# Columns two images ahead, second statistics read two steps later, block matrices spread by GpSimd

### What is the reference?

```python
def reference(x, cls_tok, ...):
    h = _L0_tok_ref(x, ...)            # dwt2 three times, bands weighted by softmax(flat @ Wd + bd), idwt2 back
    h = concatenate([broadcast(cls_tok), h], axis=1)       # 257 rows of 256 per image
    h = h + attn(layernorm(h), R)      # softmax(x R x^T + causal mask) x
    h = h + ffn(layernorm(h), ...)     # eight experts take their 1028 best rows each
    return h
def ffn(x, ...):
    scores = (tanh(x @ gate_w.T) + 1) / 2
    vals, idx = top_k(scores.T, k)     # k = 32 * 257 / 8 = 1028
    y = layernorm(x[idx], ln_gamma, ln_beta)
    o = (gelu(y @ fc1^T + b1) @ fc2^T + b2) * vals
    return x.at[idx].add(o)
```

### What was edited?

Six edits together. The pipeline's lag is 5, so there are 37 steps. GpSimd splits the columns of image t+2 in step t instead of t+1, and starts with two images. The block matrices of image t+1 are spread by GpSimd instead of VectorE. The statistics of `H1` go into the table of step t+2 instead of t+1, so that the second layernorm of an image comes one step later, and `H1` has four buffers instead of two. VectorE takes the scores' maxima ahead of the sum `H1` instead of behind it. In the search three of the four outputs of Sign go to PSUM banks and one to `jk`, instead of four tiles of their own.

```diff
-        sgn = [sb(f"sgn{i}", [P, NT], BF16) for i in range(4)]
+        sgn = [bank[0][:, 0:NT], bank[6][:, 0:NT], bank[7][:, 0:NT], jk[:, :]]
-        H1 = [sb(f"H1{i}", [P, NH, D]) for i in range(2)]
+        H1 = [sb(f"H1{i}", [P, NH, D]) for i in range(4)]
-        LAG = 4
+        LAG = 5
+        def spread_blocks(ops, m):
+            blocks = OB[:, bass.ds(m.n, 1), :].rearrange("p b (g k) -> p (b g) k", k=CG)
+            wide = [P, LEAF, P // CG, CG]
+            return ops.tensor_tensor(OP[m.p].rearrange("p g (r k) -> p g r k", k=CG),
+                                     blocks.unsqueeze(2).to_broadcast(wide),
+                                     cst("blocks").rearrange("p (r k) -> p r k", k=CG).unsqueeze(1).to_broadcast(wide),
+                                     ALU.mult)
-        def steps(eng, emit):
+        def steps(eng, emit, ahead=1):
             def images(i, k, bounded):
                 return [Step(i, k)] + [Step(i, k + d) if not bounded or 0 <= k + d < NB else None
-                                       for d in range(1, -LAG - 1, -1)]
+                                       for d in (ahead, *range(0, -LAG - 1, -1))]
...
         @block.gpsimd
-            def emit(t, nxt, _a, b, _c, d, m):
+            def operators(m):
+                after(po, "z_done", m.n - 1)
+                apart(po)
+                spread_blocks(g, m).then_inc(s["wide"], 1)
+            def emit(t, nxt, _a, b, _c, d, e, m):
                 st = ST[t.p]
...
-                if m:
-                    po.wait_ge(s["u"], m.n + 1)
+                if e:
+                    po.wait_ge(s["u"], e.n + 1)
                     apart(po)
-                    g.tensor_copy(TUG[:, bass.ds(m.n, 1), :, :]..., U[m.p][:, :, D:DG])
+                    g.tensor_copy(TUG[:, bass.ds(e.n, 1), :, :]..., U[e.p][:, :, D:DG])
...
                 if m:
                     po.wait_ge(s["st1"], m.n + 1)
+                after(po, "base", t.n - LAG - 1)
...
                 g.tensor_scalar(O1[t.p][:, :], st[:, 10:12], 1.0, None, ALU.add).then_inc(s["nrm"], 1)
+                g.tensor_copy(TST[:, bass.ds(t.n, 1), :]..., st[:, :]).then_inc(s["tab"], 1)
+                if not isinstance(t.n, int) or t.n < NB - 1:
+                    operators(t.plus(1))
                 if nxt:
                     columns(nxt)
-                g.tensor_copy(TST[:, bass.ds(t.n, 1), :]..., st[:, :]).then_inc(s["tab"], 1)
...
             columns(Step(0, 0))
+            columns(Step(0, 1))
+            po.wait_ge(s["w8"], 1)
+            operators(Step(0, 0))
             po.wait_ge(s["st_set"], 2)
-            steps(po, emit)
+            steps(po, emit, 2)
...
         @block.vector
-            dve.wait_ge(s["w8"], 1)
-            operators(Step(0, 0))
...
-                if nxt:
-                    operators(nxt)
                 if d:
                     dve.wait_ge(s["pexp"], d.n + 1)
-                    after(dve, "tab", t.n)
-                    v.reciprocal(ST[1 - t.p][:, 14:16], rsm[d.p][:, :]).then_inc(s["rv"], 1)
+                    dve.wait_ge(s["tab"], t.n + 1)
+                    v.reciprocal(st[:, 14:16], rsm[d.p][:, :]).then_inc(s["rv"], 1)
...
-                    after(dve, "base", d.n - 1)
-                    ...                       # H1 = U * 1/sum + hc, ahead of the maxima
                 if c:
                     ...                       # nmax
+                if d:
+                    after(dve, "base", d.n - 3)
+                    dve.wait_ge(s["u"], d.n + 1)
+                    dve.wait_ge(s["rv"], d.n + 1)
+                    for h in range(NH):
+                        last = v.scalar_tensor_tensor(out=H1[d.r][:, h, :], in0=U[d.p][:, h, 0:D],
+                                                      scalar=st[:, 14 + h:15 + h], in1=hc[d.r][:, h, :], ...)
+                    last.then_inc(s["h1"], 1)
                 if d:
                     ...                       # bn_stats of H1
-                        last = v.bn_aggr(ST[1 - t.p][:, 4 + 2 * h:6 + 2 * h], bn1[:, h, :])
+                        last = v.bn_aggr(st[:, 4 + 2 * h:6 + 2 * h], bn1[:, h, :])
```

More of the change, by code:

```diff
@@ L214, in build_program @@
         TEG = sb("TEG", [P, NB, NH, NE])
-        TST = sb("TST", [P, NB + 4, 16])
+        TST = sb("TST", [P, NB + 5, 16])
         LM = sb("LM", [CG * NJ, NB, CG])
@@ L277, in __init__, with plus @@
                 self.i, self.k = i, k
+            def plus(self, d):
+                return Step(self.i, self.k + d)
             def back(self, d):
                 return Step(self.i, self.k - d)
+        def spread_blocks(ops, m):
[5 more added lines that the diff above has]
+                                     ALU.mult)
         HEAD, TAIL = 8, 28
-        def steps(eng, emit):
+        def steps(eng, emit, ahead=1):
             def images(i, k, bounded):
                 return [Step(i, k)] + [Step(i, k + d) if not bounded or 0 <= k + d < NB else None
-                                       for d in range(1, -LAG - 1, -1)]
+                                       for d in (ahead, *range(0, -LAG - 1, -1))]
             for k in range(HEAD):
@@ L405, in _, with emit @@
             rows_img = rows.rearrange("(b t) d -> b (t d)", b=NB)
-            def emit(_t, _nxt, _a, _b, _c, _d, m):
+            def emit(_t, _nxt, _a, _b, _c, _d, _e, m):
                 if m:
@@ L479, in emit @@
                         .then_inc(s["teg"], 1)
-                if m:
-                    po.wait_ge(s["u"], m.n + 1)
+                if e:
+                    po.wait_ge(s["u"], e.n + 1)
                     apart(po)
-                    g.tensor_copy(TUG[:, bass.ds(m.n, 1), :, :].rearrange("p b h e -> p (b h) e"), U[m.p][:, :, D:DG])\
+                    g.tensor_copy(TUG[:, bass.ds(e.n, 1), :, :].rearrange("p b h e -> p (b h) e"), U[e.p][:, :, D:DG])\
                         .then_inc(s["tug"], 1)
@@ L503, in emit @@
                 g.tensor_scalar(O1[t.p][:, :], st[:, 10:12], 1.0, None, ALU.add).then_inc(s["nrm"], 1)
+                g.tensor_copy(TST[:, bass.ds(t.n, 1), :].rearrange("p b k -> p (b k)"), st[:, :]).then_inc(s["tab"], 1)
+                if not isinstance(t.n, int) or t.n < NB - 1:
+                    if isinstance(t.n, int) and t.n == HEAD - 1:
+                        po.wait_ge(s["w8"], 2)
+                    operators(t.plus(1))
                 if nxt:
                     columns(nxt)
-                g.tensor_copy(TST[:, bass.ds(t.n, 1), :].rearrange("p b k -> p (b k)"), st[:, :]).then_inc(s["tab"], 1)
                 if isinstance(t.n, int) and t.n == 0:
@@ L631, in base_rows, with emit @@
                     after(act, f"base_st{m.p}", m.h * 16)
-                half = A.activation(Bs[m.p][:, h, :], H1[m.p][:, h, :], ACT.Identity,
-                                    bias=N6[m.p][:, 2 + h:3 + h], scale=O1[m.p][:, h:h + 1])
+                half = A.activation(Bs[m.p][:, h, :], H1[m.r][:, h, :], ACT.Identity,
+                                    bias=N6[1 - m.p][:, 2 + h:3 + h], scale=O1[1 - m.p][:, h:h + 1])
                 if h == 1:
                     half.then_inc(s["base"], 1)
-            def emit(t, _nxt, _a, b, c, d, m):
-                if isinstance(t.n, int) and t.n == EARLY + 7:
+            def emit(t, _nxt, _a, b, c, d, _e, m):
+                if isinstance(t.n, int) and t.n == EARLY + 8:
                     act.wait_ge(s["gt_c"], 6)
@@ L687, in emit @@
                     for h in range(NH):
-                        last = A.activation(Yp[m.p][:, h, :], H1[m.p][:, h, :], ACT.Identity,
+                        last = A.activation(Yp[m.p][:, h, :], H1[m.r][:, h, :], ACT.Identity,
                                             bias=N6[t.p][:, 4 + h:5 + h], scale=ST[t.p][:, 12 + h:13 + h])
@@ L728, in _ @@
                         with nc.allow_low_precision(reason="sums of 257 signs are exact in 16 bits"):
-                            last = A.activation(sgn[2 * eh + j][:, :], V[:, eh, :], ACT.Sign, bias=tried[:, k:k + 1], scale=-1.0,
+                            last = A.activation(sgn[2 * eh + j], V[:, eh, :], ACT.Sign, bias=tried[:, k:k + 1], scale=-1.0,
                                                 accum_out=cna[eh][:, j:j + 1])
@@ L866, in keys, with emit @@
                     last.then_inc(s["er"], 1)
-            def emit(t, _nxt, a, _b, c, d, _m):
+            def emit(t, _nxt, a, _b, c, d, _e, _m):
                 early = isinstance(t.n, int) and t.n < 4
@@ L1272, in gate_values, with emit @@
                 last.then_inc(s["vsp_t"], 1)
[L1274 to L1282, removed]
-            dve.wait_ge(s["w8"], 1)
-            operators(Step(0, 0))
-            def emit(t, nxt, a, b, c, d, m):
+            def emit(t, _nxt, a, _b, c, d, _e, _m):
                 st = ST[t.p]
@@ L1298, in emit @@
                     link(last)
-                if isinstance(t.n, int) and t.n == EARLY + 5:
+                if isinstance(t.n, int) and t.n == EARLY + 6:
```

(21 more changed lines are left out.)

### Where does the old version spend its time?

How to read it: one execution, slowest core, us unless ns; L and a number is a source line. 1 busy time by engine, 2 the same in 40 slices (tenths; PEclk the granted TensorE clock), 3 DMA queues, 4 the chain that set the end, 5 groups by cost and what they waited for, 6 DMA issues and landing times.

```text
span 805.7 us, 15762 instructions
## 1 busy us (share of the span) xinstructions
PE 706.1 (88%) x4630; PEld 638.3 (79%) x4630; DVE 563.7 (70%) x1853; ACT 460.8 (57%) x1063; POOL 467.0 (58%) x684
## 2 busy tenths in 40 slices
PE   6987999999999983625999999999989999999994
PEld 3986777777777772514898999998989999899993
DVE  3775899999999976988776684675756757644431
ACT  1003577777777776904466566656665666556551
POOL 0145577787778754616048467485584665846533
PEclk9989999999999997557899999999999999999997
DMA  9900012221222124702134334243352332432222
GB/s 256 304 8 1 30 66 67 78 78 61 70 78 78 65 73 131 146 9 72 34 51 122 69 71 127 41 106 87 51 143 39 79 111 42 131 66 48 41 27 27
DMA packets 63564, 64.15 MB, mean 80 GB/s; under 512 B 14032, under 2 KB 57104, under 8 KB 63376
## 3 DMA queue, kind: packets, MB, share of 16 engines
q1 hardware_dynamic: 50576, 46.33, 19.3%
q0 software_dynamic: 12800, 17.12, 12.9%
q10 hardware_dynamic: 128, 0.00, 0.0%
HBM read 37.90 MB, written 25.53 MB: 79 GB/s over the span
## 4 chain that ended last, share of the span: by engine, by line
PE 35%; DVE 9%; ACT 6%; issue 5%; POOL 3%; DMA 2%; POOLq 0%; DVEq 0%; ACTq 0%; SPq 0%
PE bank L1004 16%; PE bank L1018 14%; ACT sgn L729 3%; PE bank L1030 2%; PE bank L993 2%; DVE ohu L1526 1%; DVE yl L1574 1%; POOL out L564 1%; DVE jk L1551 1%; ACT bank L739 1%; POOL yg L542 1%; PE bank L983 1%; DVE hl L1581 1%; POOL w2l L523 1%; DMA raw<-in_fc1T 1%
## 5 line engine op out<-in xcount | busy, mean ns | idle before, releaser
L564 POOL DMA_INDIRECT out<-ob,sidx x72 | 114.0, 1583 | 159.8 <-ACT ob L755 145.6
L1581 DVE TENSOR_TENSOR hl<-bank,hh 128x384 fp32r<-128x384 f32 (+1 forms) x192 | 97.5, 513 | 137.8 <-ACT hh L742 133.7
L739 ACT ACTIVATE bank<-bank,b1s 128x384 f32<-128x384 f32 (+1 forms) x192 | 99.5, 518 | 138.0 <-PE bank L1004 133.0
L1004 PE MATMUL bank<-yh,w1h 128*128 128x384 f32 (+1 forms) x384 | 133.5, 348 | 9.4 <-DVE hl L1581 6.0
L1004 PE MATMUL bank<-yh,w1l 128*128 128x384 f32 (+1 forms) x384 | 123.9, 323 | 0.0
L1004 PE MATMUL bank<-yl,w1h 128*128 128x384 f32 (+1 forms) x384 | 123.5, 322 | 0.0
L1018 PE MATMUL bank<-w2h,hh 128*128 128x256 f32 x384 | 108.0, 281 | 0.0
L1018 PE MATMUL bank<-w2l,hh 128*128 128x256 f32 x384 | 108.0, 281 | 0.0
L1018 PE MATMUL bank<-w2h,hl 128*128 128x256 f32 x384 | 107.9, 281 | 0.0
L542 POOL DMA_INDIRECT yg<-rows,idx x72 | 72.6, 1008 | 44.3 <-issue 38.8
L742 ACT ACTIVATE hh<-bank 128x384 fp32r<-128x384 f32 (+1 forms) x192 | 87.8, 457 | 6.1
(11 more groups left out here) (245 smaller groups left out, 1786.1 us busy)
## 6 DMA issues: line engine op xcount, KB each, us to landing
BIG<-in_x SPq DMA_DIRECT2D x4, 2048.0 KB, 16.3
out<-Bs SPq DMA_DIRECT2D x32, 256.0 KB, 2.2
rows<-Yp SPq DMA_DIRECT2D x32, 256.0 KB, 2.4
raw<-in_fc1T SPq DMA_DIRECT2D x16, 512.0 KB
raw<-in_fc2T SPq DMA_DIRECT2D x16, 512.0 KB
yg<-rows,idx POOLq DMA_INDIRECT x72, 2.8
out<-ob,sidx POOLq DMA_INDIRECT x72, 3.8
gwb<-in_gate_w SPq DMA_DIRECT2D x1, 1024.0 KB, 7.2
```

The source lines that it names most:

```text
L564: g.indirect_dma_start(out=out_rows, out_offset=tok(ap=sidx[job.eh][0:m, t:t + 1], axis=0), in_=ob[t % 3][0:m, :], in_offset=None, compute ...
L739: A.activation(h[:, 0:cur.w], h[:, 0:cur.w], ACT.Gelu_apprx_tanh, bias=b1s[:, bass.ds(cur.e, 1), f]).then_inc(s["hact"], 1)
L1004: last = T.matmul(Lb[ring(cur, f)][:, 0:cur.w], w1s[cur.eh][i][:, d, f * P:(f + 1) * P], yT[cur.p][k][:, d, 0:cur.w], start=(n == 0), stop ...
L1581: v.tensor_tensor(hT[cur.p][1][:, f, 0:cur.w], Lb[ring(cur, f)][:, 0:cur.w], hT[cur.p][0][:, f, 0:cur.w], ALU.subtract).then_inc(s["hlo"], 1)
```

### How fast was the old version?

| | before |
|---|---|
| median of 3 runs | 807.06 us |
| the profiled execution's own time | 807.54 us |
| its span in the profile | 805.7 us |
| PE, DVE, ACT, POOL busy | 88%, 70%, 57%, 58% |
| 100 to 200 us, PE, DVE, ACT, POOL busy in us | 93.33, 92.21, 74.96, 77.99 |

### What happened to the run time?

The kernel now needs 1.6% less time.

The changed kernel takes 794.2 us as the median of four runs (793.67 to 794.89), the kernel before, beside it, 806.9 us (805.86 to 807.42): a ratio of 0.9836, interval 0.9823 to 0.9849, so 12.7 us faster by the medians.

What follows compares the result with a forecast made beforehand. The prediction took a ring of engines to hold the 7.29 us image step, then GpSimd to pace it at about 7.0 us; 807.1 - 8.4 + 1.8 = 800.5 us, range 794.5 to 808.0.

Steps and rivals of the forecast that it cites:

- the ring: Image loop: second statistics from VectorE, GpSimd's powers and columns, TensorE, VectorE again hold the 7.29 us step; the change opens it.
- wait of 1.16 us of GpSimd: Image loop: GpSimd idles 1.16 us a step for VectorE's second statistics; reading them two steps later removes this.
- that of 0.47 us of TensorE: Image loop: TensorE waits 0.47 us a step for GpSimd's columns; having columns a whole image ahead removes this.
- the 0.69 us of spreading the block matrices: Image loop: this work of 0.69 us leaves VectorE, itself nearly full, and goes to GpSimd.
- GpSimd sets the pace: Image loop after the change: GpSimd, at about 7.0 us a step, determines the step, just above TensorE.
- a floor at 6.82 us a step: Image loop: TensorE's remaining limit, the 7.29 us step less its 0.47 us wait for columns.
- The failing step: GpSimd's step in the image loop: 6.85 us, and about 7.0 us if the longer operation meets VectorE's sums in SBUF.
- 0.48 us in which VectorE's spreading had held GpSimd up: GpSimd's O instruction: 0.72 us during VectorE's spreading, 0.24 us a step later; the 0.48 us goes with that operation.
- 0.15 us for new meetings: GpSimd in the image loop: the longer matrix operation may meet VectorE's sums in SBUF, raising 6.85 to about 7.0 us.
- The gain of 0.29 us in about 29 steps, 8.4 us: Image loop: the step falls from 7.29 to 7.0 us, saving 8.4 us over about 29 steps.
- 1.8 us are lost at the ends: Outside the steady loop: about 1.3 us for one more pass of powers, about 0.5 us for a slower start.
- the Sign outputs in PSUM count as nothing: Search: moving Sign outputs to PSUM was counted as no change in time.

### Why the prediction missed its range, with the right direction

The prediction was 800.5 us with a range of 794.5 to 808.0 us, faster with a chance of 0.72. The changed kernel takes 794.2 us: faster, but by 12.7 us instead of the 6.6 us forecast, and 0.3 us below the range.

**The main cause of the gain.** The second statistics, those of the sum `H1`, are read one step later than before, so that GpSimd's single power instruction, which also serves the first layernorm of another image, no longer waits for the last thing that VectorE does in a step. With this part alone in the kernel (and the Sign outputs in PSUM, which gave nothing) a step of the image loop went from 7.333 to 6.972 us, where all parts together reach 6.882 us, and the time went from 807.4 us, beside it, to 799.7 us. It brings two more `H1` buffers with it; they were not tested apart, but in the kernel before the list of waits has none of VectorE for a reader of `H1`. It was a ring: VectorE's statistics, GpSimd's powers, ScalarE's normalized rows or GpSimd's columns, TensorE, VectorE.

**That the later statistics and the columns' lead together take the ring apart.** Half right. The wait of 1.16 us of GpSimd and that of 0.47 us of TensorE are both gone. But columns two images ahead alone left the step at 7.324 us and the time unresolved (805.2 us, ratio 0.9965 to 1.0002), and the changed kernel with columns one image ahead again had a step of 6.888 us. TensorE's wait for the columns in the timeline was only the first of two that hung on the same powers; with the columns early it stood, 0.46 us long, ahead of the transposes of the rows from the first layernorm.

**That VectorE is relieved of the 0.69 us of spreading the block matrices.** Right as a fact and small as a gain. With the matrices on VectorE and all else changed a step took 6.976 us, 0.09 us more than with them on GpSimd. The order of VectorE's work counts as much: with all else changed and the scores' maxima behind the sum `H1` a step took 7.000 us. So from 6.97 us down to 6.88 us the matrices on GpSimd and the early maxima are needed together: undoing either one gives the whole 0.09 us back.

**That GpSimd sets the pace of the changed kernel.** Right, and shown: with three of the four groups of matrices left out of the spreading, which takes 0.82 us off GpSimd and nothing off any other engine, a step fell to 6.575 us and the time to 785.7 us.

**That TensorE is a floor at 6.82 us a step.** Wrong. That was the step less TensorE's one visible wait. The floor is at most 6.575 us, the step with the shortened spreading: there TensorE is busy for 100.00 of 100 us. Before the change it was "busy" for 93.2 of 100 us, 6.84 us a step, for the same products. The ends of its matmuls are modelled in the profile, so the 0.26 us between the two are read as short stalls that count as busy; a step less the visible waits is then not the engine's work.

**The failing step: GpSimd's pace, put at about 7.0 us a step.** It is 6.88 us. The forecast took 6.13 us of work before, added 1.2 us for spreading the matrices, took off 0.48 us in which VectorE's spreading had held GpSimd up, which gives 6.85 us, and then added 0.15 us for new meetings with VectorE's sums in SBUF. For this last term there was no row, and it is the one that failed. The busy time in 120 to 220 us, before and after (window, length, then busy us and instructions of PE, PEld, DVE, ACT, POOL, granted clock, DMA share, GB/s):

```profile
120.00:220.00 100.00, 93.23 (x534) 77.10 (x534) 92.50 (x301) 75.14 (x179) 78.08 (x191) 1.00 0.22 74
```

```profile
120.00:220.00 100.00, 98.38 (x566) 81.98 (x565) 91.02 (x309) 76.65 (x188) 93.51 (x219) 1.00 0.23 78
```

GpSimd is busy for 78.08% of 7.333 us, that is 5.73 us a step, and then for 93.51% of 6.882 us, 6.44 us: 0.71 us more, though 1.28 us of work came. The rest of its instructions shrank by 0.57 us. The means show where; before (busy us, mean ns):

```profile
L466 POOL TENSOR_TENSOR ARENA<-BIG 128x256 f32 x14 | 9.7, 694 | 0.0
...
L470 POOL TENSOR_TENSOR ARENA<-ARENA 128x128 f32<-128x128 f32 x14 | 8.1, 578 | 0.0
L469 POOL TENSOR_TENSOR ARENA<-ARENA 128x128 f32<-128x128 f32 x14 | 8.0, 569 | 0.0
L503 POOL TENSOR_SCALAR O<-ST 128x2 f32<-128x2 f32 x14 | 7.2, 514 | 0.0
L501 POOL TENSOR_TENSOR N<-ST,nm 128x4 f32<-128x4 f32 x13 | 4.2, 326 | 1.9
```

and after, with the spreading (L291) and the four column instructions (L479 to L483, which were L466 to L470):

```profile
L291 POOL TENSOR_TENSOR ARENA<-OB,C 128x512 f32<-128x512 f32 x15 | 19.1, 1276 | 0.0
...
L480 POOL TENSOR_TENSOR ARENA<-BIG 128x256 f32 x14 | 10.8, 771 | 0.0
L479 POOL TENSOR_TENSOR ARENA<-BIG 128x256 f32 x14 | 8.6, 613 | 0.0
L482 POOL TENSOR_TENSOR ARENA<-ARENA 128x128 f32<-128x128 f32 x14 | 8.1, 578 | 0.0
L483 POOL TENSOR_TENSOR ARENA<-ARENA 128x128 f32<-128x128 f32 x14 | 6.3, 448 | 0.0
L523 POOL TENSOR_SCALAR O<-ST 128x2 f32<-128x2 f32 x15 | 3.6, 240 | 0.0
...
L521 POOL TENSOR_TENSOR N<-ST,nm 128x4 f32<-128x4 f32 x15 | 3.0, 201 | 2.2
```

So the 7.333 us of before, less 1.16 us of wait, plus 0.71 us, are 6.88 us, as measured. The 0.48 us held in the mean: the spreading on VectorE had stretched one GpSimd instruction in each step, O in seven of the steps and else N or the first column instruction, and without it O is 0.27 us shorter, N 0.13 us and the first column instruction 0.08 us. The 0.15 us for new meetings did not come. VectorE's sums `H1` had met GpSimd's columns before the change too (L469 and L470, 569 and 578 ns), and after it they meet the second to the fourth column instruction (771, 578 and 448 ns). In the kernel with three of the four groups of matrices left out, where the sums met none of the four, one of the first two and one of the last two took:

```profile
L481 POOL TENSOR_TENSOR ARENA<-BIG 128x256 f32 x16 | 9.8, 613 | 0.0
...
L483 POOL TENSOR_TENSOR ARENA<-ARENA 128x128 f32<-128x128 f32 x16 | 6.4, 399 | 0.0
```

Against these 613 and 399 ns the meetings with the sums cost 0.35 us a step before and 0.39 us after: 0.04 us more instead of 0.15. The rest of the 0.57 us, 0.13 us, lies in the short copies and in how closely the instructions follow each other, and is not split further. The spreading itself (1.27 to 1.29 us in all 32 images) ran beside VectorE operations that read PSUM and was never held up.

The Trainium skill ("GPSIMD Engine Reference", Specifications) says that GpSimd shares its SBUF interfaces with VectorE and contends with "DVE instructions in a 2-port perf mode or with two SBUF inputs". The trace of the kernel before agrees: O took 0.72 us where it began 0.06 us after the two-input spreading on VectorE (170.96 and 170.90 us). Where it had begun 0.01 us before it, O took 0.24 us, and the next instruction that began under the spreading took 1.00 us instead of 0.61:

```profile
178.25 0.24 POOL L503 TENSOR_SCALAR O<-ST 128x2 f32<-128x2 f32 x1
178.26 0.72 DVE L1279 TENSOR_TENSOR ARENA<-OB,C 128x512 f32<-128x512 f32 x1
...
178.45 1.00 POOL L466 TENSOR_TENSOR ARENA<-BIG 128x256 f32 x1
```

**The gain of 0.29 us in about 29 steps, 8.4 us.** It was 14.8 us, 6.4 us more. The pace of 6.88 instead of 7.0 us makes 3.5 us of that. The step before was read as 7.29 us from one pair of O instructions, but four such distances in a row were 6.75, 7.29, 7.29 and 8.04 us, and the mean step was 7.333 us, which makes 1.2 us. The remaining 1.7 us come from 31 steps instead of 29 and from the first six images, in which the pipeline fills: the difference was 0.45 us in each of the 25 steps from image 6 on, 11.2 us, and 0.6 us in each of the six before, 3.6 us. Which part gives how much of these 3.6 us is only partly told: columns two ahead alone gave 2.7 us there and the late statistics alone 1.3 us.

**That 1.8 us are lost at the ends.** Right in the sum, in part by luck: 1.8 us more from the last product to the last power, and 0.1 us at the start, instead of 1.3 and 0.5.

**That the Sign outputs in PSUM count as nothing.** Right in time. Three of each four became faster, but the search did not: from its first Sign to the first count of its last part (L1456, then L1468) it is 23.75 us before (319.64 to 343.39) and 23.76 us after (306.80 to 330.56). A group of each kernel, before and then after:

```profile
L729 ACT ACTIVATE sgn<-V,T 128x257 bf16<-128x257 f32 x44 | 21.7, 497 | 0.0
```

```profile
L756 ACT ACTIVATE bank<-V,T 128x257 f32<-128x257 f32 x33 | 15.2, 459 | 0.0
...
L756 ACT ACTIVATE jk<-V,T 128x257 bf16<-128x257 f32 x11 | 5.5, 498 | 0.0
```

Of each four outputs one stays in SBUF at 498 ns, and over the search the chain that ended last now runs mostly through VectorE's instructions; before, 95% of it was Signs. "ScE→PSUM is faster than ScE→SBUF" says the Trainium skill ("ScalarE: Activation LUTs", Step-by-step: what each stage is for); the 459 against 497 ns agree.

The range was too narrow on the fast side. By the prediction's own floor of TensorE the time comes to 807.1 - 29 x 0.47 + 1.8 = 795.3 us, and the low end of 794.5 us lay just below it; TensorE's floor is at least 0.25 us a step lower than was thought.

### What carries over to other kernels?

When one instruction serves two stages of a pipeline (here the powers of both layernorms), the later stage's input delays the earlier stage's output; read that input one step later, and check whether the visible wait behind it (here the columns) is the only one that hangs on it. A lead on the operand that the trace names does nothing while a second operand comes from the same source. A floor for TensorE should be taken from a stretch in which it waits for nothing, or from a run with its rival relieved, not from a step less its visible waits. And a cost for two engines that meet in SBUF is the difference to the meetings that the kernel has already: compare each instruction's mean with its fastest one.

### What did the runs show of the hardware?

The spreading of 512 columns takes 1.28 us on GpSimd and 0.70 us on VectorE, 1.83 times; moving it still shortened the step, as GpSimd's other instructions took 0.57 us less a step than before the change. Not all of that is the move: with the matrices back on VectorE in the changed kernel GpSimd was busy for 78.58 of 100 us with a step of 6.976 us, 5.48 us a step, against 6.44 - 1.28 = 5.16 us for the same instructions with the spreading on GpSimd, so 0.32 us go with it. Both sides pay for such a meeting: VectorE's sums `H1`, which read two SBUF operands too, took 619 ns in the mean beside the columns before the change, 679 ns after it, and 476 ns in the kernel with three groups of matrices left out, where they met no column instruction; and the spreading itself, back on VectorE in the changed kernel, took 0.93 us there instead of 0.70. The busy time of TensorE grew from 93.2 us of 100 before the change to 100.00 with the shortened spreading, while its work in a step stayed the same and the step shrank from 7.333 to 6.575 us, so that 6.84 us of "busy" held at least 0.26 us that a step can do without. The granted clock was 1.00 in all of these stretches.
